# Edge weights of the second message passing kept in their PSUM bank, with two further results written there in place

## What was changed

The product of the two factors is written back into the first factor's PSUM bank, and not into the SBUF tile `w`; every later use reads it from there. The product of the gathered scalars and the second quarter overwrites that quarter (tile `x0w` goes away), and the weighted dot product overwrites the fourth quarter. The three-way product now comes ahead of the scalar one. Since the bank stays in use, TensorE may refill it only when the message of two tiles earlier is finished (`s_msg`), where before the multiplication of the factors (`s_w2`) was enough. No operation is added or taken away.

```diff
-        dot, x0w = s.sb("dot", [P, 2, P]), s.sb("x0w", [P, 2, P])
+        dot = s.sb("dot", [P, 2, P])
...
-                    ws, msgs = w[:, par, :], msg[:, par, :]
+                    ws, msgs = pws[par][:], msg[:, par, :]
...
-                    vec.tensor_tensor(ws, pws[par][:], ws, ALU.mult).then_inc(s_w2, 1)
+                    vec.tensor_tensor(ws, ws, w[:, par, :], ALU.mult).then_inc(s_w2, 1)
                     st.wait()
                     st.did(vec.tensor_tensor(dot[:, par, :], dot[:, par, :], xd[:, par, 2 * P:3 * P], ALU.add))
                     vec.wait_ge(s_w2, t + 1)
                     need(vec, s_seg, t - 1)
-                    st.did(vec.tensor_tensor(x0w[:, par, :], x0, ws[:, P:2 * P], ALU.mult))
                     st.did(vec.tensor_tensor(three(msgs[:, P:D]), three(xs[:, par, P:D]),
                                              ws[:, 2 * P:3 * P].unsqueeze(1).broadcast_to([P, 3, P]), ALU.mult))
+                    st.did(vec.tensor_tensor(ws[:, P:2 * P], x0, ws[:, P:2 * P], ALU.mult))
                     st.did(vec.tensor_tensor(msgs[:, 0:P], xs[:, par, 0:P], ws[:, 0:P], ALU.mult))
                     vec.wait_ge(s_st, DV * t + 2)
-                    st.did(vec.tensor_tensor(dot[:, par, :], dot[:, par, :], ws[:, 3 * P:D], ALU.mult))
+                    st.did(vec.tensor_tensor(ws[:, 3 * P:D], dot[:, par, :], ws[:, 3 * P:D], ALU.mult))
                     vec.wait_ge(s_st, DV * t + 4)
                     for c in range(3):
                         m = msgs[:, P * (c + 1):P * (c + 2)]
-                        vec.scalar_tensor_tensor(m, x0w[:, par, :], sh[:, t, 1 + c:2 + c], m, ALU.mult, ALU.add)
+                        vec.scalar_tensor_tensor(m, ws[:, P:2 * P], sh[:, t, 1 + c:2 + c], m, ALU.mult, ALU.add)
                     st.wait()
-                    vec.tensor_tensor(msgs[:, 0:P], msgs[:, 0:P], dot[:, par, :], ALU.add).then_inc(s_msg, 1)
+                    vec.tensor_tensor(msgs[:, 0:P], msgs[:, 0:P], ws[:, 3 * P:D], ALU.add).then_inc(s_msg, 1)
...
                 def weights(b, k):
                     t, par, cols = EU * b + k, k // B % 2, slice(P * (k % B), P * (k % B + 1))
                     pe.wait_ge(s_hid, 4 * b + k // B + 1)
-                    need(pe, s_w2, t - 1)
+                    need(pe, s_msg, t - 1)
```

## The computation

```python
w = ssp(edge_attr @ W_f1) @ W_f2 * (ssp(s0 @ W_s1) @ W_s2)
w1, w2, w3, w4 = jnp.split(w, 4, axis=-1)
x0e, x1e = split_irreps(x[edge_src])
sh0, sh1 = (edge_sh[:, 0], edge_sh[:, 1:4])
out0 = w1 * x0e * sh0[:, None] + w4 * (jnp.einsum('eum,em->eu', x1e, sh1) / jnp.sqrt(3.0))
out1 = w2[:, :, None] * x0e[:, :, None] * sh1[:, None, :] + w3[:, :, None] * x1e * sh0[:, None, None]
edge_feat = merge_irreps(out0, out1)
out = jax.ops.segment_sum(edge_feat, edge_dst, num_segments=old_x.shape[0])
```

## Where the time went without the edit

| what | value |
|---|---|
| time, median of 3 (lowest to highest) | 4909.57 us (4898.82 to 4921.01) |
| the profiled execution's own time | 4905.5 us |
| its span in the trace | 4903.4 us |
| PE busy over the span | 4390.7 us (90%) |
| VectorE (DVE) busy | 3737.6 us (76%) |
| GpSimd (POOL) busy | 3088.6 us (63%) |
| ScalarE (ACT) busy | 2083.7 us (42%) |
| first and last start of the weights' matmuls | 2640.6 to 4668.3 us |

### One profiled run, no edit

How to read it: one execution, slowest core, us unless ns; L and a number is a source line. 1 busy time by engine, 2 the same in 40 slices (tenths; PEclk the granted TensorE clock), 3 DMA queues, 4 the chain that set the end, 5 groups by cost and what they waited for, 6 DMA issues and landing times. The chain is left out here.

```text
span 4903.4 us, 61416 instructions
## 1 busy us (share of the span) xinstructions
PE 4390.7 (90%) x16601; PEld 2263.3 (46%) x16601; DVE 3737.6 (76%) x9358; ACT 2083.7 (42%) x4527; POOL 3088.6 (63%) x2739
## 2 busy tenths in 40 slices
PE   6899979999699999969786999999999999999967
PEld 3346632222355554446563444444444555555543
DVE  6722249999899997648664888888888888888873
ACT  1112222222233331123263666666666666666630
POOL 0677767777577762013324888888878888888710
PEclk9999989999899999979897999999999999999988
DMA  4223127777677771166577988999989988998854
GB/s 154 78 83 125 48 85 210 210 210 210 160 210 210 209 197 58 51 216 193 176 259 234 209 207 205 211 210 210 212 207 207 208 203 209 207 208 206 185 157 138
DMA packets 361844, 881.31 MB, mean 180 GB/s; under 512 B 67295, under 2 KB 119502, under 8 KB 361257
## 3 DMA queue, kind: packets, MB, share of 16 engines
q0 software_dynamic: 216464, 662.10, 54.4%
q1 hardware_dynamic: 132639, 188.67, 11.9%
q10 hardware_dynamic: 12426, 26.88, 1.5%
HBM read 663.42 MB, written 214.45 MB: 179 GB/s over the span
## 5 line engine op out<-in xcount | busy, mean ns | idle before, releaser
L2016 POOL DMA_INDIRECT mid_acc<-m_out,m_il x416 | 750.9, 1805 | 144.9 <-issue 111.9
L2006 POOL DMA_INDIRECT m_drow<-mid_drow,m_ig x416 | 468.7, 1127 | 246.6 <-issue 120.4
L427 POOL DMA_INDIRECT mid_slots<-sort_rec,f_row x416 | 411.4, 989 | 241.1 <-PE f_acc L614 120.2
L956 PE MATMUL m_pm<-m_vrow,m_same 128*128 128x512 f32 x880 | 494.2, 644 | 44.2 <-DVE m_vrow L897 37.4
L2406 PE MATMUL m_pm<-m_msg,m_same 128*128 128x512 f32 x832 | 470.4, 648 | 61.6 <-ACT m_out L2235 26.3
L2006 POOL DMA_INDIRECT m_srow<-mid_srow,m_ig x416 | 439.3, 1056 | 126.8 <-issue 120.1
L805 PE MATMUL s_pq<-queries_q,s_same 128*128 x880 | 475.8, 642 | 39.9 <-DVE s_krow L744 21.2
L730 POOL DMA_INDIRECT s_krow<-mid_att_rows,s_ix x440 | 416.6, 947 | 147.0 <-issue 113.7
L881 POOL DMA_INDIRECT m_vrow<-mid_att_rows,m_ix x440 | 417.1, 948 | 144.1 <-issue 128.9
L2398 PE MATMUL m_pws<-m_w,m_hid 32*128 32x512 f32 x832 | 465.0, 638 | 26.0 <-DVE m_hid L2063 19.1
L2399 PE MATMUL m_pwf<-m_w,m_hid 32*128 32x512 f32 x832 | 467.7, 642 | 0.0
(11 more groups left out here) (384 smaller groups left out, 8619.4 us busy)
## 6 DMA issues: line engine op xcount, KB each, us to landing
mid_att_rows<-f_rows SPq DMA_DIRECT2D x75, 256.0 KB, 2.0
mid_ys<-e_y SPq DMA_DIRECT2D x57, 256.0 KB, 2.5
e_line<-in_src_lines POOLq DMA_DIRECT2D x52, 256.0 KB
m_line<-in_src_lines SPq DMA_DIRECT2D x104, 128.0 KB
m_xT<-mid_xhT SPq DMA_DIRECT2D x100, 128.0 KB
g_a<-mid_acc SPq DMA_DIRECT2D x50, 256.0 KB, 3.7
keep_w<-in_w SPq DMA_DIRECT2D x16, 512.0 KB, 8.7
s_krow<-mid_att_rows,s_ix POOLq DMA_INDIRECT x440, 3.7
```

Source lines behind the costliest of these rows:

```text
L427: pool.indirect_dma_start(io["slots"], bass.IndirectOffsetOnAxis(ap=sort.row[:, e:e + 1], axis=0), sort.rec[:, e, :], None,).then_inc(s_pu ...
L956: pe.matmul(pm[k % 4][:, 0:D], mine, vrow[:, k % SS, :], start=True, stop=True)
L2006: pool.indirect_dma_start(row, None, table, bass.IndirectOffsetOnAxis(ap=ig[:, n, t:t + 1], axis=0),).then_inc(s_g[t % S], 16)
L2016: pool.indirect_dma_start(io["acc1"][k % NACC], bass.IndirectOffsetOnAxis(ap=il[:, t:t + 1], axis=0), out[:, k % R, :], None, compute_op=A ...
```

## Forecast, written ahead of the run

It took GpSimd's stream of indirect transfers to bind the changed stage; with 0 us from VectorE's operations and 10 us let through from the late refill, it predicted 4920 us, range 4880 to 4985.

## On the chip

The edit hardly moved the run time (+0.29%).

| kernel | median | lowest to highest | runs | ratio to before (95% interval) |
|---|---|---|---|---|
| before | 4914.94 us | 4897.7 to 4933.19 | 42 | |
| changed | 4923.6 us | 4910.2 to 4962.67 | 42 | 1.0029 (1.0017 to 1.0042) |

What follows compares the result with a forecast made beforehand.

Steps and rivals of the forecast that it cites:

- GpSimd's transfers bind the stage: Changed stage: GpSimd's stream of indirect transfers sets the tile's period, 4.92 us, about 0.93 us of it idle.
- VectorE's operations cost nothing more with PSUM: VectorE's operations: at most tens of ns each from the new places, taken up by idle time; 0 us on the path.
- The late refill: TensorE's bank refill: 114 us of delay, mostly hidden by VectorE's 170 us of row waits; 10 us let through.
- GpSimd freed by operands in PSUM: Rival: VectorE operations with two SBUF operands hold up POOL; moving one frees 0.1 us per tile, 42 us; chance one in eight.

## Afterwards

### Why the prediction was right, and by what cancellation

The prediction named no change as likeliest, at 4920 us within 4880 to 4985; measured were 4923.6 us, 0.29% above before. The main cause of this small slowdown is shown: TensorE may refill the weights' PSUM bank only when the message is finished, which alone, with every operand left in SBUF, took 4954.13 us, 0.97% above before; the operands moved to PSUM take back all but 0.29% of it.

**GpSimd's transfers bind the stage: right before the change, no longer alone after it.** Per tile they took 4.92 us, the whole period, 0.93 us of it idle time between them. Afterwards the three instructions need only 3.78 us, but GpSimd waits 105 us for TensorE's hidden product and 37 us for the finished message, so that the engines hold each other at 4.95 us.

**VectorE's operations cost nothing more with PSUM: right.** The prediction allowed some tens of ns per operation and put 0 us on the path. The 512-column product took 689 ns against 681, the 384-column one 542 against 549.

**The late refill: mechanism right, the share let through far too small.** The prediction worked out 114 us of delay, a strike of 1.1 us in one tile of four, hid nearly all of it in VectorE's 170 us of waiting for gathered rows, and let 10 us through. The delay itself was, if anything, set too low: in the trace before, 139 of the 416 tiles had their weights started ahead of the message that the new wait asks for, by 150 us in sum. The refill wait alone cost about 48 us (0.97% of 4913 us; 41 us by the medians). The failed step was to hold a sum of idle time against a sum of delays: that VectorE's idle time could absorb them was not given by their totals. In the changed kernel VectorE's wait for rows fell from 155 to 33 us, and two of its other waits, for ScalarE's half of the hidden rows and for TensorE's query products, rose from 84 to 190 us in sum. Along which of the waits the delay reaches the end stays open: with TensorE's hidden and inner products put ahead of the weights the kernel took 4937.97 us and had new waits of its own. The later a refill comes, the more it costs: after the factors' product it is the kernel before; after the sixth of the message's ten steps, with the operands in SBUF, it cost 0.19% (4916.42 us, the altered order of two operations included); at the message's end 0.97%.

**GpSimd freed by operands in PSUM: given one chance in eight, but it happened.** The prediction priced it at 42 us for 0.1 us per tile. GpSimd's three instructions shortened by 0.22 us per tile in the changed kernel, and the time gained was about 30 us with the earlier refill (4890.27 against 4916.42 us for the same operations in the same order, only this operand moved) and about 33 us with the late one. In the pair with the earlier refill VectorE's own work shortened by 0.05 us per tile as well, so that not all of the gain need be GpSimd's. The trace before had a hint: the scatter's median of 1.63 us lay well under its mean of 1.80. In the changed kernel all 89 scatters that began during VectorE's 384-column product took 1.62 to 1.63 us; before, the 42 such scatters took 2.05 us in the mean. The page "SBUF — State Buffer" of the Trainium skill (Who interferes with whom) says that a VectorE instruction with two SBUF inputs contends with a GpSimd instruction that reads SBUF; the traces agree for indirect transfers (2.05 us in the mean beside that product with both inputs in SBUF, 1.62 with one in PSUM). The same section infers that such an instruction does not stall descriptor generation; whether the lengthened part of the scatter is that, no trace shows, but the instruction that issues the transfer was lengthened.

The forecast was thus right in time by luck, because two effects cancelled in large part: a cost of about 48 us, of which it had let 10 through, and a gain of about 33 us, which it had left out of its likeliest case. Using the PSUM product only up to the message's sixth step and refilling from there took 4890.27 us, 0.42% below before: there the gain is kept and most of the cost is not paid.

### What to carry to other kernels

Where GpSimd issues indirect transfers back to back, count the VectorE operations that run beside them with both inputs in SBUF: here, moving one input to PSUM shortened GpSimd's instructions (4.02 to 3.89 us per tile) and did not lengthen VectorE's work (4.17 to 4.12 us). A buffer used in place lives longer, so look at who refills it: the price is that engine's lost run-ahead (0.97% here with the refill at the end of the message), and taking only the uses that come early in the buffer's life cut it. Idle time summed over a stage does not tell how much delay it can take up; a run with the wait alone does.

### What the runs showed of the hardware that was not expected

- A scatter that begins beside a 384-column VectorE product with both inputs in SBUF takes 2.05 us in the mean (up to 3.23), and 1.62 us beside the same product with one input in PSUM (1.62 to 1.63 in 89 cases).
- In the kernel before and in the changed one, every scatter of the stretch 2800 to 4640 us that overlapped no VectorE operation with both inputs in SBUF took at most 1.64 us (8 and 156 of them); all longer ones, up to 4.02 us, overlapped one.
- VectorE pays little: the product that such scatters met took 549 ns in the mean with both inputs in SBUF, 542 with one in PSUM.
- Writing a 128x512 product into PSUM and not into SBUF took 8 ns more (689 against 681).
